# Attention, experts and a state-space mixer on one core: expert slots written out, expert weights in chunks of 2176 bytes, time steps made turned

**Trace summary.** The page is one execution under the profiler, slowest core; times in us unless marked ns, Lnnn a source line. Parts: engine busy times, 40 slices in busy tenths (PEclk is TensorE's granted clock), DMA queues, the critical chain, the costliest instruction groups (busy, mean ns, idle before and its releaser), DMA issues. The chain is left out here.

```text
span 1829.4 us, 36349 instructions
## 1 busy us (share of the span) xinstructions
PE 1565.1 (86%) x11858; PEld 1275.5 (70%) x11875; DVE 899.6 (49%) x2062; ACT 715.8 (39%) x1769; POOL 637.4 (35%) x625
## 2 busy tenths in 40 slices
PE   4998989897388999966999989998999847998996
PEld 3787777776277888855767667676776437887885
DVE  3666666664422222217577675775756452222221
ACT  2665666564022222214444354443544202222221
POOL 5555554553024334423231213312132202433442
PEclk9999999998699999986999999998999768999998
DMA  5244534543586674322000100001000047676433
GB/s 191 101 162 177 191 135 151 191 179 150 214 343 167 205 218 81 70 46 76 13 30 19 47 20 30 30 18 48 18 18 19 36 159 295 173 257 167 75 70 45
DMA packets 49279, 211.91 MB, mean 116 GB/s; under 512 B 6944, under 2 KB 6944, under 8 KB 41504
## 3 DMA queue, kind: packets, MB, share of 16 engines
q1 hardware_dynamic: 31568, 166.58, 23.7%
q0 software_dynamic: 17472, 40.90, 11.7%
q10 hardware_dynamic: 144, 3.15, 0.5%
HBM read 136.94 MB, written 73.66 MB: 115 GB/s over the span
## 5 line engine op out<-in xcount | busy, mean ns | idle before, releaser
L1238 PE MATMUL bank<-ring,halves 128*128 x1872 | 343.4, 333 | 29.4 <-issue 19.6
L1238 PEld LDWEIGHTS bank<-ring,halves 128*128 128x128 f32 x1872 | 301.2, 190 | 60.9 <-issue 60.7
L491 POOL TENSOR_TENSOR arena<-arena 128x1024 f32<-128x1024 f32 x64 | 123.8, 1934 | 150.1 <-DVE arena L567 148.6
L1617 DVE SCALAR_TENSOR_TENSOR arena<-arena 128x256 f32<-128x256 f32 x240 | 139.8, 624 | 14.9 <-ACT arena L1828 12.0
L766 PE MATMUL bank<-arena 128*128 128x128 f32 x1024 | 128.0, 285 | 12.7 <-ACT arena L663 11.7
L766 PEld LDWEIGHTS bank<-arena 128*128 128x128 f32 x1024 | 121.9, 199 | 19.2 <-ACT arena L663 14.6
L1502 POOL TENSOR_TENSOR arena<-arena 128x1024 f32<-128x1024 f32 x16 | 31.5, 1968 | 290.4 <-ACT arena L1879 263.0
L687 ACT ACTIVATE arena<-arena 128x256 f32<-128x256 f32 x256 | 126.3, 499 | 0.0
L1141 ACT ACTIVATE halves<-bank 128x512 fp32r<-128x512 f32 x78 | 46.6, 597 | 198.0 <-PE bank L1224 198.0
L2077 PE MATMUL bank<-arena 128*128 128x512 f32 x256 | 117.1, 611 | 1.2 <-ACT arena L1872 1.2
L1151 ACT ACTIVATE arena<-bank 128x512 f32<-128x512 f32 x78 | 46.6, 598 | 161.6 <-PE bank L1265 127.0
(11 more groups left out here) (259 smaller groups left out, 3325.3 us busy)
## 6 DMA issues: line engine op xcount, KB each, us to landing
ring<-expert_halves SPq DMA_DIRECT2D x16, 4352.0 KB, 14.2
expert_halves<-expert_high SPq DMA_DIRECT2D x16, 1088.0 KB, 5.6
expert_halves<-expert_rest SPq DMA_DIRECT2D x16, 1088.0 KB, 7.8
arena<-in_w_dram SPq DMA_DIRECT2D x8, 1088.0 KB, 7.2
normalised_rows<-arena SPq DMA_DIRECT2D x33, 256.0 KB, 2.1
arena<-in_x_dram SPq DMA_DIRECT2D x32, 256.0 KB, 3.0
arena<-mid_rows SPq DMA_DIRECT2D x32, 256.0 KB, 2.7
w_in_raw<-in_in_w_dram SPq DMA_DIRECT2D x1, 4640.0 KB, 16.0
```

Of the source, the lines that this page charges most:

```text
L491: nc.gpsimd.tensor_tensor(held, held, spread(rinv[:, HG * g:HG * g + HG], 2, 2 * P), ALU.mult)\
L1238: last = nc.tensor.matmul(bank[1 + 2 * par + part][:, 0:INTER], rows_parts[a][:, par, k * P:k * P + P], weights(at, b, (2 * k + part) * IN ...
L1617: last = nc.vector.scalar_tensor_tensor(out=slot[:, j], in0=cin[:, c, k:k + PAIR], scalar=taps[:, c, k:k + 1], in1=slot[:, j], op0=ALU.mul ...
```

**Old kernel.**

- median of 3 runs: 1822.49 us (1820.96 to 1830.76)
- the profiled execution: time, span: 1831.55 us, 1829.4 us
- granted TensorE clock, mean: 0.93
- busy: PE, DVE, ACT, POOL: 1565.1, 899.6, 715.8, 637.4 us
- expert stages, about 464 to 820 and 1470 to 1829 us; slots 507 to 820 us: PE busy 278.6 of 313 us
- mixer, 900 to 1450 us: PE busy 519.1 of 550 us
- one expert into the ring, issue to landing: 4352 KB, 14.2 us by the median
- a gather and a scatter-add, issue to landing: 3.5 us and 4.7 us by the median

**Computes.**

```
x = x + attention(layernorm(x))      # 16 heads, window of 128, 2 x 1024 rows of 512
x = x + ffn(layernorm(x))            # 8 experts, the best 2 of each row, inner width 352
x = x + mixer(layernorm(x))          # Mamba-2: 16 heads of 64, state 128, blocks of 64
x = x + ffn(layernorm(x))            # same expert weights again

def ffn(x):                          # as the reference has it, in effect
    probs = softmax(x @ gate_w.T); topw, sel = top_k(probs, 2)
    g, u = split(x @ w1[e].T, 2)
    return sum over e of topw[e] * (silu(g) * u) @ w2[e].T

def mixer(x):
    z, xBC, dt_raw = split(x @ in_proj_w.T)     # dt_raw: 16 columns
    dt = softplus(dt_raw + dt_bias)
    ...
```

**Patch.** Four parts. (1) The HBM copy of the expert weights is laid out in 16 chunks of 544 floats (2176 bytes) per partition and expert, and the stores, and the loads into the ring, go by these chunks. (2) In attention the load of the next expert's half is issued ahead of the stores, and waits for the split of the half before in place of that half's store. (3) In an expert stage TensorE's program is written out for all 39 slots, with no loop; the two register reads for slot s + 2 stand after the first and the second pass of the second product of slot s, and the ring's loads from expert 1 on wait until two slots' rows are turned. (4) The mixer's raw time steps are made with the weights as the stationary operand (12 matmuls of 256 columns in place of 24 of 16), copied out by ScalarE and turned back with two transposes; VectorE takes them up after the normalisation of the tile before, not ahead of it.

```diff
-RING = 4
+RING, CHUNK = 4, (W1E + W2E) // 8
@@ attention, SyncE
             def load_half(e, par):
-                after(sp, half_out[par], 32 * e)
+                after(sp, half_rest, 4 * e + 2 * par - 2)
...
             def store_half(e, par):
                 sp.wait_ge(half_rest, 4 * e + 2 * par + 2)
                 for j in range(2):
-                    sp.dma_start(w_split[one(e), :, j, par * HALF:par * HALF + HALF].rearrange("a p n -> p a n"),
-                                 w_parts[j][par].bitcast(F32)).then_inc(half_out[par], 16)
+                    sp.dma_start(w_split[one(e), j, 4 * par:4 * par + 4].rearrange("a c p n -> p (a c) n"),
+                                 w_parts[j][par].bitcast(F32).rearrange("p a (c n) -> p (a c) n", n=CHUNK))\
+                        .then_inc(half_out[par], 16)
...
                 if ahead:
                     load(t + 4, par)
+                if again:
+                    load_half(i + 1, par)
                 store_half(i, par)
                 store(t, par)
                 if again:
                     load_again(t + 2, par)
-                    load_half(i + 1, par)
                 scored.store(sp, t)
@@ load_expert
-    eng.dma_start(core.ring[:, e % RING].bitcast(F32), w_split[e]).then_inc(done, 16)
+    eng.dma_start(core.ring[:, e % RING].bitcast(F32).rearrange("p a (c n) -> p (a c) n", n=CHUNK),
+                  w_split[e].rearrange("a c p n -> p (a c) n")).then_inc(done, 16)
@@ run_slots, SyncE
+            sp.wait_ge(rows_turned, 2)
             for e in range(1, EXPERTS):
                 sp.wait_ge(weights_in, 16 * e)
                 if e == RING and in_w is not None:
-                    sp.wait_ge(rows_turned, 2)
@@ run_slots, TensorE
             def place_of(s):
-                return pe.value_load(place[0:1, bass.ds(s, 1)], min_val=0, max_val=RING - 1)
-
-            def expert_here(s):
-                pe.wait_ge(weights_in, pe.value_load(needed[0:1, bass.ds(s, 1)], min_val=16, max_val=16 * EXPERTS))
+                return pe.value_load(place[0:1, s:s + 1], min_val=0, max_val=RING - 1)
+
+            def need_of(s):
+                return pe.value_load(needed[0:1, s:s + 1], min_val=16, max_val=16 * EXPERTS)
...
-                for a, b in PASSES:
+                for j, (a, b) in enumerate(PASSES):
                     for k in range(KI):
...
+                    pass_done(j)
                 last.then_inc(y_made, 1)
 
-            def step(s, par, turn_after):
-                mine, following = place_of(s), place_of(s + 1)
-                expert_here(s + 1)
-                up(s + 1, 1 - par, 0, following)
-                turn_act(s, par)
-                up(s + 1, 1 - par, 1, following)
-                turn(s + 2, par, turn_after)
-                down(s, par, mine)
...
-            with pe.Fori(1, loops) as i:
-                for par in range(2):
-                    step(2 * i + par, par, i + 1)
...
+            def look_up(s, j):
+                if s < SLOTS and j == 0:
+                    places[s] = place_of(s)
+                if s < SLOTS and j == 1:
+                    needs[s] = need_of(s)
...
+            for s in range(SLOTS):
+                if s < SLOTS - 1:
+                    pe.wait_ge(weights_in, needs[s + 1])
+                    up(s + 1, 0, places[s + 1])
+                turn_act(s)
+                if s < SLOTS - 1:
+                    up(s + 1, 1, places[s + 1])
+                if s < SLOTS - 2:
+                    turn(s + 2)
+                down(s, places[s], lambda j: look_up(s + 2, j))
@@ mamba, VectorE
-                if front:
-                    magnitudes(link, n)
                 if not first:
                     dve.wait_ge(out_made, t)
                     scored.normalise(dve, t - 1, xo)
                 rows_done(link, t, 0)
+                if front:
+                    magnitudes(link, n)
@@ mamba, ScalarE
+            def turned_steps_out(n):
+                act.wait_ge(dt_turned, n + 1)
+                after(act, dt_made, n)
+                nc.scalar.activation(dtT[0:H], small[0:H, 0:PAIR], ACT.Copy).then_inc(dtT_ready, 1)
@@ mamba, TensorE
             def raw_steps(n):
                 pe.wait_ge(xr_ready, 2 * n + 2)
                 after(pe, mag_ready, n)
+                for a, b in PASSES:
+                    for k in range(KD):
+                        last = nc.tensor.matmul(small[0:H, 0:PAIR], w_parts[b][:, k, INNER + XBC:WIN_COLS],
+                                                x_parts[a][:, k], start=((a, b, k) == (0, 0, 0)),
+                                                stop=((a, b) == PASSES[-1] and k == KD - 1))
+                last.then_inc(dt_turned, 1)
+
+            def steps_by_row(n):
+                pe.wait_ge(dtT_ready, n + 1)
+                pe.nop(nofuse=True)
                 for par in range(2):
-                    for a, b in PASSES:
-                        for k in range(KD):
-                            last = nc.tensor.matmul(small[:, DT + par * H:DT + par * H + H],
-                                                    x_parts[a][:, k, par * P:par * P + P],
-                                                    w_parts[b][:, k, INNER + XBC:WIN_COLS],
-                                                    start=((a, b, k) == (0, 0, 0)),
-                                                    stop=((a, b) == PASSES[-1] and k == KD - 1))
+                    last = nc.tensor.transpose(small[:, DT + par * H:DT + par * H + H], dtT[0:H, par * P:par * P + P],
+                                               core.ident[0:H, 0:H])
                 last.then_inc(dt_made, 1)
...
                 from_states(t, pp, 0)
+                if front:
+                    steps_by_row(n)
@@ hybrid_block
-        w_split = nc.dram_tensor("expert_halves", (EXPERTS, P, 2, WE), F32).ap()
+        w_split = nc.dram_tensor("expert_halves", (EXPERTS, 2, 8, P, CHUNK), F32).ap()
```

More of the change, by code:

```diff
@@ L1219, in _, with turn @@
         def _(pe):
-            def turn(s, par, turn):
-                pe.wait_ge(gathered[par], 16 * turn + 16)
+            def turn(s):
+                par = s % 2
+                pe.wait_ge(gathered[par], 16 * (s // 2) + 16)
                 after(pe, rows_rest, s)
@@ L1229, in weights, with up @@
                 return core.ring[0:P, bass.ds(at, 1), b, first:first + n].rearrange("p a n -> p (a n)")
-            def up(s, par, part, at):
+            def up(s, part, at):
+                par = s % 2
                 if part == 0:
@@ L1242, in up, with turn_act @@
                 last.then_inc(up_made if part else gate_made, 1)
-            def turn_act(s, par):
+            def turn_act(s):
                 pe.wait_ge(act_ready, s + 1)
@@ L1248, in turn_act @@
                     n = P if k < KI - 1 else LAST_I
-                    last = nc.tensor.transpose(bank[5][0:n, k * P:k * P + P], silu[:, par, k * P:k * P + n],
+                    last = nc.tensor.transpose(bank[5][0:n, k * P:k * P + P], silu[:, s % 2, k * P:k * P + n],
                                                core.ident[:])
@@ L1253, in place_of, with down @@
             def place_of(s):
-                return pe.value_load(place[0:1, bass.ds(s, 1)], min_val=0, max_val=RING - 1)
-            def expert_here(s):
-                pe.wait_ge(weights_in, pe.value_load(needed[0:1, bass.ds(s, 1)], min_val=16, max_val=16 * EXPERTS))
-            def down(s, par, at):
+                return pe.value_load(place[0:1, s:s + 1], min_val=0, max_val=RING - 1)
+            def need_of(s):
+                return pe.value_load(needed[0:1, s:s + 1], min_val=16, max_val=16 * EXPERTS)
+            def down(s, at, pass_done):
+                par = s % 2
                 pe.wait_ge(act_rest, s + 1)
                 after(pe, y_ready, s - 1)
-                for a, b in PASSES:
+                for j, (a, b) in enumerate(PASSES):
                     for k in range(KI):
@@ L1267, in down @@
                                                 start=((a, b, k) == (0, 0, 0)), stop=((a, b) == PASSES[-1] and k == KI - 1))
+                    pass_done(j)
                 last.then_inc(y_made, 1)
-            def step(s, par, turn_after):
-                mine, following = place_of(s), place_of(s + 1)
-                expert_here(s + 1)
-                up(s + 1, 1 - par, 0, following)
-                turn_act(s, par)
-                up(s + 1, 1 - par, 1, following)
-                turn(s + 2, par, turn_after)
-                down(s, par, mine)
[L1279 to L1284, removed]
-            pe.wait_ge(cleared, 1)
-            for par in range(2):
-                step(par, par, 1)
-            with pe.Fori(1, loops) as i:
-                for par in range(2):
-                    step(2 * i + par, par, i + 1)
[L1291 to L1299, removed]
+            places, needs = {}, {}
+            def look_up(s, j):
[3 more added lines that the diff above has]
+                    needs[s] = need_of(s)
```

(17 more changed lines are left out.)

**Effect.** Faster: a run takes 3.8% less time than it did.

The changed kernel took 1755.44 us (median of 4 runs, 1753.02 to 1758.76) against 1823.4 us (the kernel before, with one run more than in its table above), a ratio of 0.962 with a 95% interval of 0.959 to 0.966: 68 us faster.

| stretch | before | after | difference |
|---|---|---|---|
| constants, ahead of attention | 14.6 | 14.6 | 0 |
| attention | 448.6 | 430.7 | -17.9 |
| sort to the first turned rows, experts 1 | 41.0 | 32.0 | -9.0 |
| slots, experts 1 | 304.0 | 295.6 | -8.4 |
| start of the mixer | 23.1 | 23.1 | 0 |

The account below looks back on a forecast made before the run. TensorE was taken to bound expert stages and mixer, a ScalarE, VectorE and GpSimd chain attention. Terms 23 + 11 + 3 + 9 + 6 = 52 us off 1822.5, shaded to 47, gave 1776 us, range 1750 to 1804.

Parts of the forecast that it names:

- a term of 3 us: Stage starts: chunks of 2 KB in the expert weights' loads may let the gathers through sooner, 3 us.
- one of 11 us: Stage starts: ring loads held back until two turns free about 8 us per stage, 15 together; 11 kept.
- attention: ScalarE waits 20.4 us for expert halves, now asked for ahead of stores; perhaps a third counts, 6 us.
- the mixer: Time steps: 24 narrow matmuls become 12 and two transposes, saving 1.2 us in each of 8 turns, 9 us.
- the slots: Expert stages: TensorE's slots written out, register reads under matmuls, 0.3 us less in each of 78 slots, 23 us.
- the late first turns: Stage start: gather's issue ends at 494.6 us, rows turned only at 504.3, behind three expert loads in the queues.
- the way to the other side: Expert slots: straight code fetched once, each slot stopping 1.0 us, adds 43 us against 29: 1836 us; slower by over 0.5% 0.03.
- perhaps a third: Attention: the share of ScalarE's 20.4 us of waits for expert halves taken to count in the chain, 6 us.

**Why the prediction was right in its time and wrong in its shares.**

The forecast was 1776 us (1750 to 1804); measured were 1755.4 us, 68 us faster than before instead of 47. The direction and the range held. The shares did not: a term of 3 us was the largest part, and one of 11 us was worth nothing in the end. That the time fell inside the range is in part luck: by stages the chunks came out some 30 us above their term, attention 12 and the mixer 7, the hold and the slots 19 and 9 below theirs.

**Main cause: the length of the runs in which expert weights come from HBM.** The ring of expert weights was loaded in one run of 34816 bytes per partition, and the change cut these to 2176. With the old runs put back alone the kernel took 0.987 of the time before, against 0.962 for the whole change, and its expert slots were 37 us longer (312.3 and 306.0 us against 295.6 and 285.9). The chunks alone, added to the kernel before, gave 0.985, about 27 us of the 68; and with the ring loads no longer held back, chunks or old runs made the difference between 0.965 and 0.981, so the cause doesn't hang on the other parts. Runs of 8704 bytes gave as much as 2176 (0.965), and gave it also when they lay in the old places, by partition (0.965), so it is the run's length and not its address.

What the long runs cost is seen in TensorE's waits for gathered rows behind the first turn, in the kernel with all the other changes: 50.1 us in the two stages' slots with runs of 34816 bytes, 21.7 us with 8704 in the old places and 19.8 in the new ones, the longest 17.1, 4.3 and 7.2 us; another 7.6 us were matmul time at a lower granted clock (0.94 against 0.96 and 0.98). With the loads at once the cost moves in part to the starts: the first turned rows come 41 us after the stage before with long runs, 35 us with chunks. Gathers and scatter-adds go by another queue than the loads, and in the packet records the two take turns: in the middle of a load of 34816-byte runs, each packet of a gather came with about one run of the load, of 1.3 us, and the gather, which starts all its packets within 1.2 to 1.4 us with no load beside it, needed 5.1 to 6.9 us. In the second stage, where the ring's are the only large loads, the longest gather landed after 13.8 us with runs of 34816 bytes, 11.1 with 8704 and 7.5 with 2176. The Trainium skill, DMA: Bandwidth & Descriptors, section Queues, rings and completion order, states that each DMA engine takes turns between its queues a packet at a time; by that rule a gather waits behind one packet of a load for each packet of its own, and the trace agrees, with a run of the load as its packet: the loads' queue moved the same 166.58 MB in 31568 packets with the long runs and in 37712 and 74576 with the shorter ones. TensorE's waits fell with the first step only (50.1, 19.8 to 21.7 and 21.7 us), although the gathers landed sooner with the second as well. The likely reason is that rows are asked for ahead, and a slot of about 7 us hides most of what is left; no run shows it.

The forecast gave the chunks 3 us, with no row for it, and left the late first turns to the hold. The failed step is that term. The slots before held 11.1 us of waits for gathers; the chunks alone took 9.5 us of them, 7.0 us of matmul time and 11.0 us at the two starts. The signs were there: gathers that landed after 13.9 us at the most against 3.5 by the median, and scatter-adds after 15.9 against 4.8. The forecast also put the late first turn down to three expert loads in the queues. SyncE asks for an expert only when the one before has landed, and in the trace before the change one load alone, asked for at 490.22 us and landed at 504.41, was beside the gather of 491.41 us, which landed at 504.23: a single load in long runs goes with a gather of 12.8 us.

**The loads held back until two slots' rows are turned** were to give 8 us at each stage's start, 11 us net. The starts did get 9 us shorter in each stage. But with the hold taken out and the chunks kept they were only 3 us longer (34.9 and 35.6 us), while the slots were 8.4 and 5.3 us shorter (287.2 and 280.6 us): the loads meet later gathers instead. That kernel's ratio is 0.965, with an interval of 0.962 to 0.967, which leaves no gain to be seen for the hold. With the old runs it is no better: without the hold the starts were 20 us longer in sum and the slots 31 us shorter (587.4 against 618.3 us), the ratio 0.981 against 0.987. What the hold gained at the start was there, as forecast; what it gave back was put at 4 us and measured 14 us beside chunks and 31 beside the old runs. The longest wait left in the first stage's slots, 10.9 us, falls right behind the moment where the mixer's input weights and an expert are asked for 1.2 us apart. The input weights (4640 KB over 128 partitions) come in runs of 37120 bytes in every kernel here, and the longest gathers of all, 22.4 us with the old expert runs, 16.6 with 8704 and 16.1 with 2176 bytes, were under way beside them. That cutting these runs, or parting the two loads, would help was not tried.

**The slots written out** were to save 23 us. With TensorE's old program put back alone the slots were 14 us longer in sum (303.0 and 292.8 us), the kernel 0.975 against 0.962. The mechanism was right: the next group starts 0.70 us after the last three matmuls, 1.29 us and up with reads and loop, and no slot stops to fetch straight code, which the forecast named as the way to the other side. The size was too high: 14 us and not 23. The quicker TensorE waits more for gathers, 21.7 us in the two stages against 6.2 with the old program.

**Attention** was to give 6 us, a third of ScalarE's 20.4 us of waits for expert weights; it gave 18. Most of a wait of ScalarE counts there, and with the old layout but the new order attention was 430.3 us, as short as with both: the order alone does it. With the old order put back beside the chunks the kernel's ratio went to 0.973; 12.6 us of such waits came back and attention was 8 us longer. The chunks alone shortened it by 7 us, and add nothing once the order is changed. The step that failed is the share "perhaps a third", for which no row spoke. TensorE's waits for ScalarE's rows fell from 11.7 to 0.7 us, so the chain did pass through it.

**The mixer** was to give 9 us, and gave 16. The matmuls did as forecast: twelve wide ones and two transposes take 1.7 us in place of 2.8. What was missed stands behind them. After the 24 narrow matmuls the granted clock of the next eight fell to between 0.53 and 0.57 in six of seven turns, and they took 3.3 to 3.6 us in place of 1.94: the lower of TensorE's two levels, 1.2 in place of 2.4 GHz, for most of that stretch. Of the first such turn before the change, the eight matmuls and the engines in the narrow stretch and in theirs (us, busy us and count of PE, PEld, DVE, ACT, POOL, granted clock, DMA share, GB/s):

```profile
967.71 3.63 PE L2086 MATMUL bank<-arena 128*64 128x512 f32 x8
...
965.00:967.70 2.70, 2.70 (x24) 2.69 (x24) 1.07 (x2) 0.00 (x0) 0.00 (x0) 1.00 0.05 13
967.70:971.20 3.50, 3.50 (x9) 0.72 (x8) 1.61 (x4) 0.00 (x0) 0.00 (x0) 0.51 0.20 75
```

After the wide ones the clock stays at 1.00 in these six turns; in the first turn it is low behind either form (0.50 and 0.54). That is 1.5 us beside 1.0 us in an ordinary turn, some 18 us in the seven turns; at the mixer's start 2.7 us were lost to a wait for ScalarE that grew from 4.9 to 7.6 us. With the narrow form put back alone the mixer took 643.0 us, as before the change (642.8), and the clock fell again, to between 0.53 and 0.61 in the six turns, so VectorE's new order has no part in the gain that can be seen. The Trainium skill, TensorE: Matmul & The Clock Gate, section What's actually happening, states that the low clock is the default and activity lifts it. The trace agrees that the clock hangs on what the engine did before, as it fell behind the narrow form and not behind the wide one, but the records of busy time don't tell the two apart: TensorE counted as busy for 2.70 of the 2.70 us in which the narrow matmuls ran at 1.00, before it fell. Whether the 16 columns or the full weight load for each matmul make the clock fall was not separated.

**Whether the parts add depends on the measure.** Undone one by one they cost 2.4, 1.1, 1.1, 1.3 and 0.2% by the ratios (chunks, order, time steps, slots, hold), 6.1% in sum where the whole is 3.8%. By the stages that each touches they cost 35, 8, 16, 14 and -8 us (without the hold the stages were shorter), 65 of the 73 us between the two profiled spans. Each of the percentages is taken against the changed kernel's one ratio, whose interval reaches 0.966, so an error in it stands in all five. For the same reason it is not shown that the chunks earn more beside a quick TensorE: the ratios say 2.4% when they are taken from the changed kernel and 1.5% when they are added to the kernel before, but in the two expert stages it is 35 us with the hold, 32 us without it, and 27.5 us in the kernel before.

**What to carry to other kernels.**

When small gathers or scatter-adds run beside large loads, look at the longest landing times beside the median, and at the bytes in one run of the load: cutting 34816 to 8704 was worth as much as cutting to 2176, and cost the load less (16.2 against 18.4 us). Price a wait by what stands behind it in the chain: of ScalarE's 20 us of waits in attention 18 counted, of the 23 us forecast for TensorE in the slots 14. Behind matmuls with few columns read the granted clock of the next stretch, as their cost can lie there, and don't take a delay of loads for a gain before the waits that come later are counted.

**What the runs showed of the hardware.**

- A gather lands in 3.5 to 3.8 us by the median (4.2 in the changed kernel's second stage). Beside ring loads the longest in the second stage took 12.5 to 14.4 us with runs of 34816 bytes (the kernel before, the old layout alone, and with the loads not held back), 11.0 and 11.1 with 8704, 7.0 to 7.7 with 2176. In the first stage the longest took 10.4 to 22.4 us and does not rank the run lengths, as the mixer's input weights are loaded there too, in runs of 37120 bytes.
- A DMA packet of a ring load is one run: 1.3 us for 34816 bytes, 0.33 for 8704, 0.09 for 2176. Beside the longest runs a gather's packets and the load's alternate one for one.
- A ring load of 4352 KB landed in 14.2 to 14.9 us in runs of 34816 bytes, 16.2 to 16.7 in runs of 8704, and 16.9 to 18.7 in runs of 2176: shorter runs are slower for the load itself, with held-back loads 14.9, 16.2 and 18.4 us.
- 24 matmuls of 16 columns without a gap between them (2.76 us) are followed, in ordinary turns, by eight that run at a granted clock of 0.53 to 0.69; twelve of 256 columns (1.48 us) by eight at 1.00.
- Straight code for 39 slots, about 7 us each, brought no stop for fetching; the instruction queue carried 1.47 MB in place of 1.00.
